# Cross-attention on differences to the last key, its score matmuls waiting bank by bank

## The chip, the cores and the metric

One NeuronCore of a Trainium2 chip runs the whole program. The metric is device time in microseconds (us). The kernel before takes 1032.35 us, the median of 3 runs (1031.74 to 1034.06). PE is TensorE, DVE VectorE, ACT ScalarE, POOL GpSimd, SP the engine that issues the DMAs.

## The reference

A two-layer perceiver on x (64 batches x 32 tokens x 128). Each layer adds a cross-attention over 257 context rows, then a self-attention or comparison, then a feed-forward part. Only the cross-attention is touched by the change; it runs once per layer:

```python
q = split_heads(x_norm @ Wq.T + bq)      # 16 heads of 8
k = split_heads(ctx @ Wk.T + bk)         # 257 keys
v = split_heads(ctx @ Wv.T + bv)
attn = softmax(einsum('bhqd,bhkd->bhqk', q, k) / sqrt(8))
out = einsum('bhqk,bhkd->bhqd', attn, v) @ Wo.T + bo
```

The softmax does not change when one vector is subtracted from all keys of a batch, and since its weights sum to one, sum p (v - v_last) + v_last is the same as sum p v.

## The kernel before

Tokens are taken in G = 16 groups of 128 (BG = 4 batches of 32 tokens). Each batch has KM = 256 keys in two blocks of 128 (KB = 2), and a last key, the 257th, which is handled apart. Heads are taken in NC = 4 chunks of 4 heads: chunk c uses the rows 32c to 32c+31 of TensorE and writes the score bank c. Every engine runs its own hand-written list: a function `body` for a group g, in a hardware loop over the middle groups and written out for the first and the last ones. Semaphores alone tie the lists together. `body` at g works on group g and finishes group g-1.

For batch b of a group, in the names of the code:

- SP loads ctxT[:, b] (128 KB, one buffer for each b); `kv` multiplies it by Wk and Wv into the bank KVB; `k_copy` (ACT) and `v_copy` (DVE) empty it.
- POOL's `q_blocks` spreads the queries over a block-diagonal q_bd and copies the last key, computed once for all batches into kl_all, into column 256 of kT.
- `scores` (L287) is four matmuls, one per chunk, each with 32 rows of the array, into four banks. It waits once for all four exponentials of the batch before (`exp_sb` at NC * n).
- `maxes` (DVE, L519) takes each bank's negative maximum, `exps` (ACT, L443) the exponential with its row sum, 257 columns wide.
- `turn` (L294) transposes the probabilities of a key block into ONE (copied by DVE) or TWO (copied by ACT); `pv` (L307) multiplies them with v_key, using 32 columns of the array for each chunk, into OTB.
- Once per group: `rec_blocks` and `rec_T` turn the reciprocal sums into rT; `last` (POOL), `last_T` (PE, L325, ACT copies plT) and `last_values` (PE, L332, with vl_bd built by POOL, L652) add the last key's values to OTB. For them q_proj also multiplies vl_in by Wv (L263) and DVE copies vl. Then `scale_out` (DVE, L555), `own_heads` (POOL, L661 and L664), `project_out` (PE, L339) and `update` (DVE, L562), the last step of a group.

A 32-row piece, a 32-column piece and the whole array are three ways to divide TensorE; the lists change between them some dozen times in a group.

## Time and profile before

| what | value |
|---|---|
| median of 3 runs | 1032.35 us |
| profiled execution, own time | 1032.15 us |
| its span | 1030.3 us |
| granted TensorE clock, mean | 0.899 |
| busy: PE / weight loads / DVE / ACT / POOL | 900.1 / 600.1 / 704.6 / 731.8 / 349.8 us |
| cross-attention, layer 0 and layer 1 | about 5.6 to 260.0 us and 629.6 to 887.1 us |

Busy times are sums over the program. Matmuls overlap, so for the pace of PE the distance from the start of one block to the start of the next is read, not a block's length. An engine that is idle less than the others bounds only the stage in which it is so.

### The profile page before, as it was taken

What the parts mean: (1) busy time and instruction counts of PE and PEld (TensorE: products, weight loads), DVE (VectorE), ACT (ScalarE), POOL (GpSimd) and SP (SyncE); (2) the same over time, 40 slices, a digit from 0 to 9 for tenths busy, and PEclk for the clock granted to TensorE, in tenths of its full rate; (3) what the DMA queues carried; (4) which work ended last, traced back from release to release, by engine and by line L of the source; (5) the groups of instructions that cost most, each with busy time, mean ns of one, the idle gap of its engine ahead of it and who ended that gap; (6) DMA issues with size and microseconds to landing.
All of it is one profiled execution on the core that took longest, in us unless ns stands there. A gap on an engine that the chain in (4) does not pass through costs nothing. (4 is left out here: it accounts for less than half of the span.)

```text
span 1030.3 us, 28625 instructions
## 1 busy us (share of the span) xinstructions
PE 900.1 (87%) x8424; PEld 600.1 (58%) x8426; DVE 704.6 (68%) x2031; ACT 731.8 (71%) x2053; POOL 349.8 (34%) x814
## 2 busy tenths in 40 slices
PE   6999999998788857999999997999999999793443
PEld 4777777776577732344443434777777777451111
DVE  4777777777588846555555442777777777586886
ACT  4888888886255525898888974888888888333555
POOL 3444535443567621110011001344544444331110
PEclk9999999999699967999999998999999999755555
DMA  6111111110000000000000000111111110000000
GB/s 217 37 36 36 31 37 34 36 36 22 1 1 0 0 1 1 1 1 1 2 1 1 2 1 17 33 35 36 36 36 36 33 34 15 1 1 0 1 20 21
DMA packets 23553, 22.84 MB, mean 22 GB/s; under 512 B 2240, under 2 KB 22848, under 8 KB 23376
## 3 DMA queue, kind: packets, MB, share of 16 engines
q1 hardware_dynamic: 23504, 22.22, 7.2%
q8 instruction: 26, 0.43, 0.2%
q14 instruction: 23, 0.19, 0.1%
HBM read 21.16 MB, written 1.05 MB: 22 GB/s over the span
## 5 line engine op out<-in xcount | busy, mean ns | idle before, releaser
L443 ACT ACTIVATE probs<-scores_ps,neg_max 128x257 f32<-128x257 f32 x512 | 237.7, 476 | 24.2 <-DVE neg_max L519 22.6
L519 DVE TENSOR_REDUCE neg_max<-scores_ps 128x1 f32<-128x257 f32 x512 | 183.4, 416 | 27.2 <-PE scores_ps L287 24.9
L223 POOL TENSOR_SCALAR veps<-mv 128x1 f32<-128x1 f32 x96 | 21.5, 224 | 369.3 <-DVE mv L217 369.1
L294 PE MATMUL bank<-cols_first,probs 128*128 128x128 f32 x1024 | 143.1, 277 | 1.3 <-DVE x_all L562 0.7
L1150 ACT ACTIVATE probs<-scores_ps 128x512 f32<-128x512 f32 x205 | 111.5, 616 | 23.2 <-PE scores_ps L1052 18.9
L294 PEld LDWEIGHTS bank<-cols_first,probs 128*128 128x128 f32 x1024 | 114.4, 141 | 19.7 <-issue 16.8
L443 ACT ACTIVATION_READ_ACCUMULATOR probs<-scores_ps,neg_max 128x1 f32 x512 | 104.8, 205 | 0.0
L287 PE MATMUL scores_ps<-kT,q_bd 32*128 32x257 f32 x1024 | 92.8, 432 | 5.2 <-ACT probs L443 5.2
L1052 PE MATMUL scores_ps<-xw,disp 32*128 32x512 f32 x410 | 85.3, 651 | 0.0
L652 POOL TENSOR_TENSOR vl_bd<-vl,last_mask 16x512 f32<-16x512 f32 x32 | 40.3, 1258 | 95.1 <-PE bank L332 95.1
L1061 PE MATMUL bank<-probs,combT 128*32 128x512 f32 x512 | 65.2, 602 | 0.6 <-ACT probs L1150 0.6
L630 POOL TENSOR_TENSOR q_bd<-qT,cols_first 128x128 f32<-128x128 f32 x128 | 51.5, 402 | 37.0 <-ACT qT L428 20.8
L531 DVE COPY pT<-bank 128x512 f32<-128x512 f32 x64 | 44.0, 688 | 25.9 <-PE bank L294 25.9
L450 ACT COPY pT<-bank 128x512 f32<-128x512 f32 x64 | 37.5, 586 | 30.5 <-PE bank L294 30.5
L1052 PE MATMUL bank<-xw,disp 32*128 32x512 f32 x102 | 57.5, 643 | 0.0
L225 POOL TENSOR_TENSOR rstd<-veps,pow_half 128x1 f32<-128x1 f32 x96 | 54.6, 569 | 8.0
L287 PEld LDWEIGHTS scores_ps<-kT,q_bd 32*128 32x128 f32 x1024 | 40.6, 185 | 28.0 <-issue 24.9
L531 DVE COPY pT_odd<-bank 128x512 f32<-128x512 f32 x64 | 43.9, 686 | 12.3 <-PE bank L294 12.2
L1465 PE MATMUL scores_ps<-identb,f_xq 128*128 128x128 bf16 x16 | 4.6, 287 | 49.3 <-DVE f_xq L1547 49.3
L644 POOL TENSOR_TENSOR rec_b<-row_rec,cols_first 128x512 f32<-128x512 f32 x32 | 33.6, 1049 | 30.6 <-DVE row_rec L526 30.5
L275 PEld LDWEIGHTS bank<-cols_last,ctxT 128*128 128x128 f32 x256 | 40.5, 199 | 3.8
L275 PEld LDWEIGHTS bank<-cols_first,ctxT 128*128 128x128 f32 x256 | 40.1, 198 | 3.7
(223 smaller groups left out, 2096.0 us busy)
## 6 DMA issues: line engine op xcount, KB each, us to landing
ctxT<-in_ctx_main SPq DMA_DIRECT2D x128, 128.0 KB, 2.0
cols_last<-in_cols_last SPq DMA_DIRECT2D x1, 1057.0 KB, 9.6
x_all<-in_x SPq DMA_DIRECT2D x1, 960.0 KB, 7.0
cols_moe<-in_cols_moe SPq DMA_DIRECT2D x1, 769.0 KB, 6.4
cols_self<-in_cols_self SPq DMA_DIRECT2D x1, 646.0 KB, 8.1
out_x<-x_all SPq DMA_DIRECT2D x1, 512.0 KB, 2.9
out_x<-x_all SPq DMA_DIRECT2D x1, 384.0 KB, 2.6
cols_first<-in_cols_first SPq DMA_DIRECT2D x1, 371.0 KB, 3.0
```

What stands on the lines that cost most here:

```text
L225: pool.tensor_tensor(rstd[:], veps[:], pow_half[:], ALU.pow).then_inc(s["ln_rstd"], 1)
L275: mm = pe.matmul(KVB[:, KM + k * D:KM + (k + 1) * D], ctxT[:, b, k * P:(k + 1) * P], W["wv"][:], start=True, stop=True)
L287: pe.matmul(bank[c][:, 0:KM + 1], q_bd[own, b].rearrange("p h q -> p (h q)"), kT[own, b, :], start=True, stop=True).then_inc(s["s_mm"], 1)
L294: mm = pe.transpose(PTB[k][:, c * P:(c + 1) * P], probs[:, b, c, k * P:(k + 1) * P], ident[:])
L443: nc.scalar.activation(probs[:, b, c, :], bank[c][:, 0:KM + 1], ACT.Exp, bias=neg_max[:, b, c:c + 1], scale=1.0, accum_out=row_sum[:, b, c ...
L519: dve.tensor_reduce(neg_max[:, b, c:c + 1], bank[c][:, 0:KM + 1], AX.X, ALU.max, negate=True).then_inc(s["mx_sb"], 1)
L531: dve.tensor_copy(probsT[b % 2][:, 0].rearrange("p c q -> p (c q)"), ONE[:, :]).then_inc(s["pt0_sb"], 1)
L630: pool.tensor_tensor(q_bd[:, b], qT[:, b * S:(b + 1) * S].unsqueeze(1).broadcast_to([P, HC, S]), head_mask[:].unsqueeze(2).broadcast_to([P ...
L652: pool.tensor_tensor(vl_bd[0:BG * NC], vl[:].unsqueeze(1).broadcast_to([BG * NC, BG, D]), last_mask[:].rearrange("p (b d) -> p b d", b=BG) ...
L1052: pe.matmul(RING[n % len(RING)][:, :], disp[own, g % 2, k * P:(k + 1) * P], xw[own, g % 2], start=True, stop=True).then_inc(s["m_h_mm"], 1)
L1061: mm = pe.matmul(bank[7][32 * b:32 * b + 32, :], combT[:, g % 2, k, 32 * b:32 * b + 32], h_act[:, k % 2, b], start=(k == 0), stop=(k == NK ...
L1150: nc.scalar.activation(h_act[:, k % 2, b], RING[n % len(RING)][:, :], ACT.Gelu).then_inc(s["m_h"], 1)
```

## The change

The context is replaced by its difference to the last row. POOL subtracts ctx_last from each ctxT[:, b] in place (`difference`, four per group), and `kv` now waits for that (`ctx_df`) and not for the load. The last key's projected difference is zero, so column 256 of kT is the bias alone, written once per layer; the last key still has its score column and its part of the row sum. Its value is added by POOL at the end of own_heads as vl_all (one number per feature and batch), for which own_heads has one more step (oP). All that served the last key's values goes: `vl_input`, `last`, `last_T`, `last_blocks`, `last_values`, `vl_copy`, vl's matmul and the load of last_mask. v_copy is a plain copy now, without the bias.

In `scores` each matmul waits for its own bank's exponential alone, and the lists of all four engines are put into a new order. LayerNorm's statistics are taken two groups ahead.

```diff
             def q_proj(g):
-                n = G * l + g
                 pe.wait_ge(s["ln_xnT"], TURNS[ph] + g + 1)
-                pe.wait_ge(s["vlin"], n + 1)
-                pe.matmul(ONE[0:BG * NC, P:P + D], vl_in[:].rearrange("p b c -> p (b c)"), W["wv"][:],
-                          start=True, stop=True)
+                if not (isinstance(g, int) and g == 0):
+                    pe.wait_ge(s["pt0_sb"], BG * (G * l + g - 1) + 2)
...
-                pe.wait_ge(ctx_ld[b], 16 * (G * l + g + 1))
+                pe.wait_ge(ctx_df[b], G * l + g + 1)
...
-                pe.wait_ge(s["exp_sb"], NC * n)
                 for c in range(NC):
                     own = slice(32 * c, 32 * c + 32)
+                    if not (isinstance(g, int) and g == 0 and b == 0 and l == 0):
+                        pe.wait_ge(s["exp_sb"], NC * (n - 1) + c + 1)
...
-            def last_T(g):
...
-            def last_values(g):
...
-            def body(g, prev, cur, more):
+            def body(g, prev, cur, more, far):
                 n = BG * (G * l + g)
                 if cur:
                     scores(g, 0)
                 if prev:
+                    pv(g - 1, 2)
                     pe.wait_ge(s["pt0_sb"], n - 1)
                     turn(g - 1, 3, 0)
-                    pe.wait_ge(s["pt1_sb"], n - 1)
-                    turn(g - 1, 3, 1)
                 if cur:
                     kv(g, 2)
                 if prev:
+                    pe.wait_ge(s["pt1_sb"], n - 1)
+                    turn(g - 1, 3, 1)
                     rec_T(g - 1)
-                    pv(g - 1, 2)
-                    pv(g - 1, 3)
                 if cur:
                     scores(g, 1)
-                if prev:
-                    last_T(g - 1)
-                if cur:
+                    kv(g, 3)
                     pe.wait_ge(s["r_sb"], G * l + g)
                     turn(g, 0, 0)
-                    kv(g, 3)
+                    pe.wait_ge(s["pt1_sb"], n)
+                    turn(g, 0, 1)
                 if prev:
-                    last_values(g - 1)
-                if cur:
-                    pe.wait_ge(s["plt_sb"], G * l + g)
-                    turn(g, 0, 1)
-                    scores(g, 2)
+                    pv(g - 1, 3)
                 if more:
                     norm_T(g + 1)
                 if cur:
+                    scores(g, 2)
+                    pe.wait_ge(s["pt1_sb"], n + 1)
+                    turn(g, 1, 1)
+                    pe.wait_ge(s["pt0_sb"], n + 1)
+                    if more:
+                        pe.wait_ge(s["ln_xnT"], TURNS[ph] + g + 2)
+                    turn(g, 1, 0)
                     pv(g, 0)
                 if more:
+                    kv(g + 1, 0)
                     q_proj(g + 1)
-                    kv(g + 1, 0)
...
                     scores(g, 3)
                 if prev:
                     pe.wait_ge(s["pt1_sb"], n + (2 if cur else 0))
                     project_out(g - 1)
+                if cur:
+                    if more:
+                        pe.wait_ge(s["qT_sb"], G * l + g + 2)
...
+                    turn(g, 2, 0)
                 if more:
                     kv(g + 1, 1)
                 if cur:
-                    pv(g, 1)
...
                     turn(g, 2, 1)
+                    pv(g, 1)
...
+            def scale_out(g):
...
-                dve.wait_ge(s["lk_mm"], n + 1)
+                dve.wait_ge(s["pv_mm"], BG * (n + 1))
...
+            def difference(g, b):
+
                 n = G * l + g
-                wait_apart(pool, (s["q_mm"], n))
-                pool.tensor_copy(vl_in[:], ctx_last[:, bass.ds(BG * g, BG)].unsqueeze(2).broadcast_to([P, BG, NC])).then_inc(s["vlin"], 1)
+                pool.wait_ge(ctx_ld[b], 16 * (n + 1))
+                pool.tensor_tensor(ctxT[:, b, :], ctxT[:, b, :],
+                                   ctx_last[:, bass.ds(BG * g + b, 1)].broadcast_to([P, KM]), ALU.subtract).then_inc(ctx_df[b], 1)
...
                 pool.wait_ge(s["oh_sb"], n + 1)
+                pool.tensor_tensor(oP[:], oH[:, :, 0], oH[:, :, 1], ALU.add).then_inc(s["op_sb"], 1)
+                pool.wait_ge(s["op_sb"], n + 1)
                 pool.wait_ge(s["out_mm"], n)
-                pool.tensor_tensor(oS[:], oH[:, :, 0], oH[:, :, 1], ALU.add).then_inc(s["ot_sb"], 1)
-
-            def body(g, prev, cur, more):
+                pool.tensor_tensor(oS[:], oP[:], vl_all[:, bass.ds(BG * g, BG)].unsqueeze(2).broadcast_to([P, BG, S]),
+                                   ALU.add).then_inc(s["ot_sb"], 1)
+
+            def body(g, prev, cur, more, far):
                 if prev:
-                    last(g - 1)
                     rec_blocks(g - 1)
+                    own_heads(g - 1)
+                else:
+                    ln_pow(pool, ph, 1)
                 if more:
-                    vl_input(g + 1)
-                    ln_pow(pool, ph, g + 1)
+                    difference(g + 1, 1)
+                    difference(g + 1, 2)
+                    q_blocks(g + 1, 0)
+                if far:
+                    ln_pow(pool, ph, g + 2)
                 if cur:
-                    last_blocks(g)
+                    add_bias(pool, ph, g, r_x[l]["bo"])
+                if far:
+                    difference(g + 2, 0)
+                if more:
+                    q_blocks(g + 1, 1)
+                    q_blocks(g + 1, 2)
+                    difference(g + 1, 3)
+                    q_blocks(g + 1, 3)
```

What PE runs from its second block of scores on, in the middle loop before (one instruction to a row, "waits" are the semaphores; REGISTER_ALU and ISA rows only set a register or wait):

```order
L287 MATMUL scores_ps<-kT,q_bd 128x257 [waits exp_sb]
L287 MATMUL scores_ps<-kT,q_bd 128x257 x3
L325 MATMUL bank<-cols_first,p_last 16x128 [waits plast,pt1_sb]
L292 REGISTER_ALU [waits r_sb]
L294 MATMUL bank<-cols_first,probs 128x128 [waits exp_sb]
L294 MATMUL bank<-cols_first,probs 128x128 x3
L271 REGISTER_ALU [waits ctx_ld3]
L273 MATMUL bank<-ctxT,cols_first 128x256 [waits v_sb,kT_sb]
L275 MATMUL bank<-cols_first,ctxT 128x128 x2
L332 MATMUL bank<-plT,vl_bd 128x128 [waits vlbd,plt_sb]
L332 MATMUL bank<-plT,vl_bd 128x128 x3
L294 MATMUL bank<-cols_first,probs 128x128 [waits exp_sb,plt_sb]
```

and in the same place now:

```order
L283 MATMUL scores_ps<-kT,q_bd 128x257 [waits exp_sb]
L282 REGISTER_ALU
L283 MATMUL scores_ps<-kT,q_bd 128x257 [waits exp_sb]
L266 REGISTER_ALU [waits ctx_df3]
L268 MATMUL bank<-ctxT,cols_first 128x256 [waits v_sb,kT_sb]
L270 MATMUL bank<-cols_first,ctxT 128x128 x2
L290 MATMUL bank<-cols_first,probs 128x128 [waits exp_sb,r_sb]
L290 MATMUL bank<-cols_first,probs 128x128 x3
L290 MATMUL bank<-cols_first,probs 128x128 [waits exp_sb,pt1_sb]
L290 MATMUL bank<-cols_first,probs 128x128 x3
L295 REGISTER_ALU
L303 MATMUL bank<-pT_odd,v_key 32x128 [waits v_sb,pt1_sb,pt0_sb]
```

The last key's transpose and its four value matmuls are gone, the two halves of turn 0 stand together, group g-1's last pv comes behind them, and each score matmul of the loop has a register step and a wait of its own.

POOL in the middle loop, around own_heads, before:

```order
L652 TENSOR_TENSOR vl_bd<-vl,last_mask 16x512 [waits lk_mm,vl_sb]
L242 ISA [waits x_moved,x_upd]
L242 TENSOR_TENSOR xb<-x_all,row_first 128x128
L661 TENSOR_TENSOR oH<-oT 128x256 [waits ot_sb,om_sb]
L664 TENSOR_TENSOR oS<-oH 128x128 [waits out_mm,oh_sb]
L629 ISA [waits qT_sb]
L630 TENSOR_TENSOR q_bd<-qT,cols_first 128x128 [waits s_mm]
L633 ISA
L633 COPY kT<-kl_all 128x1
```

and now, from the loop's start:

```order
L593 TENSOR_TENSOR rec_b<-row_rec,cols_first 128x512 [waits rt_mm]
L603 TENSOR_TENSOR oH<-oT 128x256 [waits ot_sb,om_sb]
L605 TENSOR_TENSOR oP<-oH 128x128 [waits oh_sb]
L608 ISA [waits out_mm,op_sb]
L608 TENSOR_TENSOR oS<-oP,vl_all 128x128
L575 ISA
L576 ISA [waits ctx_ld1]
L576 TENSOR_TENSOR ctxT<-ctxT,cols_first 128x256
L576 ISA [waits ctx_ld2]
L576 TENSOR_TENSOR ctxT<-ctxT,cols_first 128x256
L584 ISA [waits qT_sb]
L585 TENSOR_TENSOR q_bd<-qT,cols_first 128x128 [waits s_mm]
```

own_heads comes straight behind rec_b, with one step more, and behind it stand the differences, of which the row of ctx_ld1 waits for a load; the 16x512 product is gone.

## Rows read from the trace of the kernel before

**Rows 1.** The page, part 1: busy time and share of the span by engine.
```profile
PE 900.1 (87%) x8424; PEld 600.1 (58%) x8426; DVE 704.6 (68%) x2031; ACT 731.8 (71%) x2053; POOL 349.8 (34%) x814
```

**Rows 2.** Windows, one group: busy us of PE, PEld, DVE, ACT, POOL.
```profile
112.03:126.97 14.94, 14.94 (x173) 11.76 (x173) 11.56 (x31) 12.80 (x45) 7.03 (x18) 1.00 0.12 35
724.00:739.01 15.01, 15.01 (x177) 11.75 (x174) 11.56 (x32) 12.82 (x45) 7.02 (x18) 1.00 0.14 35
```

**Rows 3.** Source view of L562, layer 0; ns, first and last start us.
```profile
L562 DVEq FUSED_REGOPS  x14: 64/64/64, 40.0 to 234.2; - x14
```

**Rows 4.** Timeline of PE in one group: start us, length us, what runs.
```profile
134.43 0.60 PE L318 MATMUL bank<-cols_first,rec_b 128*128 128x128 f32 x4
134.96 0.64 PE L307 MATMUL bank<-pT,v_key 128*32 128x128 f32 x16
135.42 0.62 PE L307 MATMUL bank<-pT_odd,v_key 128*32 128x128 f32 x16
135.97 0.72 PE L287 MATMUL scores_ps<-kT,q_bd 32*128 32x257 f32 x8
136.62 0.28 PE L325 MATMUL bank<-cols_first,p_last 128*16 128x128 f32 x1
136.73 0.60 PE L294 MATMUL bank<-cols_first,probs 128*128 128x128 f32 x4
137.17 0.60 PE L273 MATMUL bank<-ctxT,cols_first 128*128 128x256 f32 x2
...
138.04 1.06 PE L332 MATMUL bank<-plT,vl_bd 128*128 128x128 f32 x8
138.94 0.60 PE L294 MATMUL bank<-cols_first,probs 128*128 128x128 f32 x4
...
140.88 0.39 PE L263 MATMUL bank<-cols_first,vl_in 128*16 128x128 f32 x2
141.20 0.49 PE L265 MATMUL bank<-xnT,cols_first 128*128 128x128 f32 x2
```

**Rows 5.** Timeline: one block of scores to its last exponential.
```profile
128.43 0.72 PE L287 MATMUL scores_ps<-kT,q_bd 32*128 32x257 f32 x8
...
129.16 1.42 DVE L519 TENSOR_REDUCE neg_max<-scores_ps 128x1 f32<-128x257 f32 x4
...
131.34 0.21 ACT L443 ACTIVATION_READ_ACCUMULATOR probs<-scores_ps,neg_max 128x1 f32 x1
```

**Rows 6.** Groups by shape on POOL: busy us, mean ns, idle before.
```profile
L652 POOL TENSOR_TENSOR vl_bd<-vl,last_mask 16x512 f32<-16x512 f32 x32 | 40.3, 1258 | 95.1 <-PE bank L332 95.1
L644 POOL TENSOR_TENSOR rec_b<-row_rec,cols_first 128x512 f32<-128x512 f32 x32 | 33.6, 1049 | 30.6 <-DVE row_rec L526 30.5
L661 POOL TENSOR_TENSOR oH<-oT 128x256 f32<-128x256 f32 x32 | 22.9, 715 | 7.8 <-DVE oT L555 7.8
...
L633 POOL COPY kT<-kl_all 128x1 f32 x112 | 20.8, 185 | 0.0
```

**Rows 7.** Timeline of PE's weight loads, mixture-of-experts stage.
```profile
520.58 0.19 PEld L1052 LDWEIGHTS scores_ps<-xw,disp 32*128 32x128 f32 x3 [0.17 <-ACT probs L1150]
...
521.65 0.16 PEld L1061 LDWEIGHTS bank<-probs,combT 128*32 128x32 f32 x8 [0.76 <-ACT probs L1150]
...
523.23 0.49 PEld L1052 LDWEIGHTS scores_ps<-xw,disp 32*128 32x128 f32 x8 [0.17 <-issue]
524.48 0.63 PEld L1076 LDWEIGHTS bank<-cols_moe,chT 128*128 128x128 f32 x5 [0.76 <-issue]
```

**Rows 8.** Source view of L284: a register step of PE's sequencer, ns.
```profile
L284 PEldq ALU_OP  x112: 36/36/42, 26.4 to 861.2; - x112
```

**Rows 9.** Timeline, end of layer 0: copy of rT, then the scaling.
```profile
254.05 0.58 ACT L456 COPY rT<-bank 128x512 f32<-128x512 f32 x1 [0.75 <-PE bank L318]
...
256.77 0.69 DVE L555 TENSOR_TENSOR oT<-bank,rT 128x512 f32<-128x512 f32 x1 [3.80 <-PE bank L332]
```

**Rows 10.** Tile view of ctxT: its 128 loads.
```profile
DMA to landing us min/median/max: 1.9/2.0/8.9
```

**Rows 11.** Source view of L233: DVE's normalisation, ns min/median/max.
```profile
L233 DVE TENSOR_SCALAR xn<-x_all,mv,rstd x80: 336/341/499, 4.3 to 1013.2; 128x128 f32 x60, 128x128 f32<-128x128 f32 x20
```

More of the change, by code:

```diff
@@ L563, in update, with body @@
                                   ALU.add).then_inc(s["x_upd"], 1)
[L565 removed]
+            def body(g, prev, cur, more, far):
                 spare = l == 0 and cur and not more
+                first = not prev
                 if prev:
```

191 lines of the change are left out of this document (64 added, 127 removed).

## The prediction

> **What bounds the kernel now.** I read the page's busy shares first, then the cross-attention stages alone, since the change touches nothing else. Over the program PE is busy 87% [rows 1], which says little. In one group of layer 0 it says more: of 14.94 us PE is busy 14.94, ACT 12.80, DVE 11.56, POOL 7.03 [rows 2]. Layer 1 runs the same lists, and I treat it alike. The groups are as regular as clockwork: the register step ahead of `update` runs 14 times from 40.0 to 234.2 us, so 13 distances of 14.94 us [rows 3]. PE's busy time is modelled and could hide short waits, so I took its timeline of one group and read the distance from the start of each block to the start of the next [rows 4]. The reader sees blocks that follow without a gap: the same four transposes cost 0.44 us (136.73 to 137.17) when more full-array work follows and 0.53 (134.43 to 134.96) when the array's division changes behind them; the same pv costs 0.46 and then 0.55 for that reason. So 0.09 us is the price of a change of division, and PE is what sets the 14.94 us.
>
> There is a second ring close by: scores, maxima, exponentials, next scores into the same four banks. From the start of a block of scores (128.43) to the end of its last exponential's sum (131.34 + 0.21) it takes 3.12 us [rows 5], four times 12.5 us a group. It is below PE's 14.94, but a PE list that is cut by more than 2 us would meet it.
>
> **The change, part by part.** PE loses three pieces for each group, read as distances [rows 4]: `last_T` 0.11 (136.62 to 136.73), `last_values` 0.90 (138.04 to 138.94), and vl's matmul with the hole behind it 0.32 (140.88 to 141.20). Together 1.33 us. The new order changes the array's division 14 times a group and not 13, counted in the two bodies, since pv of batches 2 and 3 no longer stand side by side: +0.09. 14.94 - 1.33 + 0.09 = 13.70 us.
>
> Does something else reach 13.70 first? I laid the new list out with the old distances: a block of scores 0.65 (135.97 to 136.62), kv 0.87 (137.17 to 138.04), four transposes 0.44, pv 0.55 with the change behind it [rows 4]; the q and output projections I take at 0.32 each, the distance of the matmul pair at 140.88, and the single `norm_T` at 0.11 + 0.09. Between the starts of the score blocks that gives
>
> - scores 0 to 1: 0.65 + 0.55 + 0.44 + 0.87 + 0.44 + 0.53 = 3.48
> - scores 1 to 2: 0.65 + 0.87 + 0.44 + 0.53 + 0.55 + 0.20 = 3.24
> - scores 2 to 3: 0.65 + 0.44 + 0.53 + 0.55 + 0.87 + 0.32 = 3.36
> - scores 3 to 0: 0.65 + 0.32 + 0.44 + 0.87 + 0.53 + 0.55 = 3.36
>
> in sum 13.44; the 0.26 to 13.70 are slower first blocks and short waits that the 14.94 holds as well. All four exceed the 3.12 of the ring, the tightest by 0.12. With one wait for the whole batch that would be thin. With a wait for each bank only the fourth matmul needs the whole 3.12, and the first is free three exponentials earlier. So the bank-wise wait is what lets PE keep 13.70; it gains nothing by itself.
>
> What that wait costs: in the loop each of the four matmuls now has a register step ahead of it. Such a step takes 36 ns [rows 8]. Below: nothing, where the sequencer runs ahead of the array. Above: three more steps in sequence for each block of scores; taken as 0.1 us each (the step and the hand-over to the wait, an estimate, about three times the row), 0.3 a block, 1.2 a group. The nearest case is a group of four row-tiled matmuls in the expert stage that have a wait each: with all four ready the next block starts 1.07 us behind (520.58 to 521.65), with the weight loads drawn out to 0.49 us by a late one 1.25 (523.23 to 524.48) [rows 7]. The four still overlap, and the block grows only by what the last one is late. I take 0.1 a group: **13.8 us**.
>
> ACT loses one small copy, DVE the vl copy; both stay under 12.8 us and so below 13.8 [rows 2]. v_copy as a plain copy of the same 256 columns I cost at no difference.
>
> POOL gains four differences (128x256, one operand a single column) and oP, and loses the 16x512 product, at 1.26 us its longest operation [rows 6]. A difference is bounded by oH, 0.72 us for 128x256 with two full inputs, and by rec_b, 1.05 us for 512 columns; it is nearest to oH, so 0.72. oP (128 columns) lies between a copy of one column, 0.19, and oH [rows 6]; I take 0.45. Six copies of 1 to 16 columns go (four into kT, p_last, vl_in), 0.19 each. POOL's work is then 7.03 - 1.26 - 1.1 + 0.45 + 2.9 = 8.0 us of 13.8: free in sum. It is not free in order. SP still loads ctxT[:, b] behind the kv before; it lands 2.0 us after issue [rows 10], then comes the difference, and the whole period of 13.8 us is there for both. But the difference stands in POOL's queue behind own_heads, and behind it wait q_blocks (for scores) and rec_b (for rec_T). Chain: from rec_T to the end of batch 3's pv PE has 0.53 + 0.65 + 0.87 + 0.44 + 0.53 + 0.55 = 3.57; the scaling on DVE takes 0.69 [rows 9]; then comes all of POOL's work, 8.0 us, with rec_b last. Total 12.3, and 0.4 for hand-overs between engines (an estimate: four at 0.1, which is what vl's 0.32 leaves over its two passes of 0.11), 12.7 us. The cover is 1.1 us, and it is gone at a difference of 1.0 us.
>
> Ends of a layer: at the tail nothing covers the chain last_T, plT, last values. rT is ready at 254.63, but the scaling starts at 256.77 [rows 9]. It now needs only pv and rT, so up to 2.1 us earlier; oP gives back 0.5. I take 1.5 us for each layer. At the start of layer 0 the first reloads of ctxT land up to 8.9 us after issue, behind the weights [rows 10]; POOL now stands at difference(1, 0) ahead of LayerNorm's power for group 1, and I charge 0.7 us for that.
>
> Sum against the profiled execution's own time, 1032.15 us (span 1030.3; the median of the runs is 1032.35, the same within 0.2): 28 steady groups (14 a layer, the first and last left out) at 1.14 us are 31.9; tails 3.0; start -0.7. 1032.15 - 31.9 - 3.0 + 0.7 = 998 us. A difference under 0.2%, 2 us, can't be told from no change here.
>
> On the port that DVE and POOL share: DVE's 128x128 normalisation takes 0.34 us at best and typically, 0.50 at most [rows 11], so a little blocking exists. The Trainium skill ("SBUF — State Buffer", "Who interferes with whom") says that a VectorE `tensor_scalar` in a two-port mode and a GpSimd operation exclude each other for the whole instruction. No row here shows a full block. By the rule each group's normalisation could stand behind a whole difference; at 0.72 us, mostly covered by v_copy's wait for pv, I would add about 0.1 us a group, 1001 us in all.
>
> **The rivals.**
>
> *PE paces the group as laid out* (the forecast): 13.5 to 14.0 us, so 28 x (1.44 to 0.94) + 2.3 = 43 to 29 us less, 989 to 1004. Chance 0.62.
>
> *POOL's chain or a late semaphore takes over in part.* A difference of 1.05 us gives 12.7 + 4 x 0.33 = 14.0; a second ring, through q's copy and q_blocks, is about as long as PE's own list (some 13.4 by the same prices, the copy's wait for ACT taken at 0.6). With hand-overs between engines that I count at nothing, 14.0 to 14.6 us: 1004 to 1020. For it: four engines in one tight order. Against it: 1.1 us of cover. Chance 0.18.
>
> *The score matmuls come apart*: register steps in full, 1.2 us a group. 13.70 + 1.2 = 14.9: 28 x 0.04 + 2.3 = 3 us less, 1029. Against it is the group at 523.23 [rows 7]. Chance 0.05.
>
> *Slower*: POOL becomes the pace. 12.7 + 4 x (d - 0.72) passes 14.94 at d = 1.28 us, as long as the 16x512 product [rows 6], which has as many elements in a row as two differences. At d = 1.5 the group is 15.8: 28 x 0.86 - 2.3 = 22 us more, 1054. The reasons would be an in-place operation or blocking at the shared port. Against it: the 32 operations of POOL over 128x256 take 0.715 us in the mean [rows 6]. Chance 0.07.
>
> *The change does not do what it says*: 14.94 was held by a ring that I did not see and the removed work was cover, so nothing moves but the tails: 1029 to 1034. Chance 0.04.
>
> *Better than laid out*: some of the short waits in the 14.94 go as well and POOL and DVE keep up, below 989. Chance 0.04.
>
> **How the numbers follow.** The time is the forecast's 998. The range 989 to 1017 holds the first case and most of the second, about 0.78. Faster: 0.62 + 0.18 + 0.04, and 0.05 from the cases around 1029: 0.89. Slower: 0.08. Same: 0.03.
>
> **What would show it.** Distances of `update` of 13.8 us; on PE no L325, L332 and L263 of old and the rest in unchanged distances; a score block still 0.65 to its successor; POOL near 8 us a group and differences of 0.6 to 0.75 us; DVE and ACT under 12.8. Wrong would be: score matmuls of one block that start over 0.1 us apart with all banks free; rec_T or a q_bd that PE waits for (POOL); weight loads of kv behind a difference; exponentials behind late maxima, so that the ring of 3.12 us grows past 3.4.

## The result, and the profile after

| | median of the runs, us | lowest to highest | ratio to before (95%) |
|---|---|---|---|
| before, same chip | 1033.0 (4 runs) | 1031.7 to 1034.1 | |
| after | 1021.7 (4 runs) | 1019.3 to 1024.0 | 0.9891 (0.9862 to 0.9920) |
| forecast | 998 | 989 to 1017 | |

The change made the kernel faster by 1.1%, a third of what I had forecast, and the time fell outside my range. The profiled execution took 1019.25 us; its span is 1017.4 us, at a granted clock of 0.900 in the mean, against 1030.3 and 0.899 before.

The page says little again: PE is still the busiest engine by far, and its busy time fell by 15.6 us where the span fell by 12.9.

```profile
PE 884.5 (87%) x8074; PEld 582.1 (57%) x8074; DVE 707.0 (69%) x1999; ACT 721.6 (71%) x2021; POOL 368.4 (36%) x756
```

One group of layer 0 and one of layer 1, in the view by windows (length of the stretch, then busy us of PE, PEld, DVE, ACT, POOL, the granted clock, DMA):

```profile
114.42:129.01 14.59, 14.52 (x162) 11.22 (x163) 11.69 (x31) 12.52 (x44) 7.55 (x16) 1.00 0.13 36
708.00:722.65 14.65, 14.57 (x172) 11.29 (x161) 11.67 (x31) 12.51 (x44) 7.54 (x16) 1.00 0.12 36
```

Against [rows 2] the group is 0.35 us shorter, not 1.14. ACT, DVE and POOL lie where I had put them, below 13.8. The register step ahead of `update` gives the same period over the layer, (216.9 - 41.7) / 12 = 14.60 us, where [rows 3] gave 14.94:

```profile
L515 DVEq FUSED_REGOPS  x13: 57/57/64, 41.7 to 216.9; - x13
```

So the place to look is PE's list. This is its timeline for one group (start, length, what runs; distances are from start to start, as in [rows 4]):

```profile
128.21 0.72 PE L283 MATMUL scores_ps<-kT,q_bd 32*128 32x257 f32 x8
128.85 0.49 PE L320 MATMUL bank<-cols_first,oS 128*128 128x128 f32 x2
...
130.50 0.60 PE L290 MATMUL bank<-cols_first,probs 128*128 128x128 f32 x4
131.03 0.65 PE L303 MATMUL bank<-pT_odd,v_key 128*32 128x128 f32 x16
131.74 1.03 PE L283 MATMUL scores_ps<-kT,q_bd 32*128 32x257 f32 x8
132.70 0.65 PE L303 MATMUL bank<-pT,v_key 128*32 128x128 f32 x16
...
135.62 0.72 PE L283 MATMUL scores_ps<-kT,q_bd 32*128 32x257 f32 x8
136.26 0.70 PE L268 MATMUL bank<-ctxT,cols_first 128*128 128x256 f32 x2
136.80 0.61 PE L270 MATMUL bank<-cols_first,ctxT 128*128 128x128 f32 x4
...
139.04 0.92 PE L283 MATMUL scores_ps<-kT,q_bd 32*128 32x257 f32 x8
139.90 1.10 PE L290 MATMUL bank<-cols_first,probs 128*128 128x128 f32 x8
```

The blocks of scores (call them S0 to S3 by batch) are not alike. S3 at 128.21 and S1 at 135.62 still take 0.64 us to their successor, as before. S0, the first block of the loop's body, takes 0.96 (131.74 to 132.70) and S2 0.86 (139.04 to 139.90). And the values ahead of S0 take 0.71 to it (131.03 to 131.74), where such a block took 0.55. That is 0.31, 0.21 and 0.16 us a group that my sum did not have.

What PE's sequencer did meanwhile is in the source view of the score matmuls' wait (L282: number, ns, first and last start). Around S0, and then around S1:

```profile
L282 PEldq ALU_OP  x3: 32/32/36, 131.8 to 132.0; - x3
```

```profile
L282 PEldq ALU_OP  x3: 32/32/32, 135.1 to 135.3; - x3
```

Both times three register steps, 0.11 us apart. Ahead of S1 they are over 0.3 us before the block begins at 135.62, under the transposes of the reciprocals. Ahead of S0 they fall inside the block, between its own matmuls. The record of a step is 32 ns long (36 in [rows 8]), but the next comes only 0.11 us later. At S0 the sequencer is late because it has first to close the loop (L159, same view, around 131):

```profile
L159 PEldq ALU_OP  x1: 32/32/32, 131.0 to 131.0; - x1
...
L159 PEldq COMPARE_BRANCH  x1: 215/215/215, 131.1 to 131.1; - x1
L159 PEldq FUSED_REGOPS  x1: 50/50/50, 131.4 to 131.4; - x1
```

From 131.0 on these and two more steps take 0.7 us, and the block of values that hides them is 0.57 us long.

The spans add up as follows (us, from the starts of the 16 updates of each layer; "between" reaches from the last update of layer 0 to the first matmul of layer 1).

| | before | after | difference |
|---|---|---|---|
| layer 0: to its first update | 40.9 | 41.9 | +1.0 |
| 12 steady distances | 179.3 | 175.3 | -4.0 |
| last three distances | 39.6 | 39.6 | 0 |
| between | 369.8 | 368.3 | -1.6 |
| layer 1: to its first update | 38.9 | 35.6 | -3.3 |
| 12 steady distances | 180.2 | 175.8 | -4.4 |
| last three distances | 38.2 | 37.7 | -0.4 |
| behind layer 1 | 143.5 | 143.4 | -0.1 |

The 1.6 us between the layers lie where the code of the two kernels is the same. In the trace's clock records the granted clock stood at half for 50 us of that stretch before and for 41 us after (means 0.93 and 0.94), so they can't be put down to the shorter lists.

### The profile page after: what moved, and what is told of

Read it like the earlier page. It is cut to its first block and busy times, and to the rows that moved or that the text cites. A ratio compares the mean times of both kernels' runs of the same rounds, so it can differ in the third digit from the quotient of the medians.

```text
span 1017.4 us, 27640 instructions
## 1 busy us (share of the span) xinstructions
PE 884.5 (87%) x8074; PEld 582.1 (57%) x8074; DVE 707.0 (69%) x1999; ACT 721.6 (71%) x2021; POOL 368.4 (36%) x756
## 5 line engine op out<-in xcount | busy, mean ns | idle before, releaser
L290 PE MATMUL bank<-cols_first,probs 128*128 128x128 f32 x1024 | 147.8, 277 | 0.8 <-DVE x_all L515 0.8
L283 PE MATMUL scores_ps<-kT,q_bd 32*128 32x257 f32 x1024 | 111.5, 431 | 2.1
L603 POOL TENSOR_TENSOR oH<-oT 128x256 f32<-128x256 f32 x32 | 23.2, 726 | 194.6 <-DVE oT L508 194.6
L500 DVE COPY v_key<-bank 128x256 f32<-128x256 f32 x128 | 54.3, 424 | 49.9 <-PE bank L270 32.8
L576 POOL TENSOR_TENSOR ctxT<-ctxT,cols_first 128x256 f32<-128x256 f32 x128 | 77.0, 613 | 9.7 <-DMA ctxT<-in_ctx_main 9.7
L283 PEld LDWEIGHTS scores_ps<-kT,q_bd 32*128 32x128 f32 x1024 | 58.0, 184 | 24.8 <-ACT probs L420 9.9
L413 ACT ACTIVATE kT<-bank,cols_first 128x256 f32<-128x256 f32 x64 | 30.4, 474 | 20.6 <-DVE v_key L500 20.2
L268 PE MATMUL bank<-ctxT,cols_first 128*128 128x256 f32 x128 | 43.2, 420 | 1.8 <-ACT kT L413 1.8
```

The costliest lines, as they stand in the source:

```text
L283: pe.matmul(bank[c][:, 0:KM + 1], q_bd[own, b].rearrange("p h q -> p (h q)"), kT[own, b, :], start=True, stop=True).then_inc(s["s_mm"], 1)
L290: mm = pe.transpose(PTB[k][:, c * P:(c + 1) * P], probs[:, b, c, k * P:(k + 1) * P], ident[:])
L500: dve.tensor_copy(v_key[:, b].rearrange("p k d -> p (k d)"), KVB[:, KM:KM + KB * D]).then_inc(s["v_sb"], 1)
L576: pool.tensor_tensor(ctxT[:, b, :], ctxT[:, b, :], ctx_last[:, bass.ds(BG * g + b, 1)].broadcast_to([P, KM]), ALU.subtract).then_inc(ctx_d ...
```

## The experiments

Four theories stood at the start. *A*: the register steps of the bank-wise waits cost PE time where its sequencer has no lead over the array. *B*: the ring of scores, maxima and exponentials sets the pace, and the bank-wise waits are needed. *C*: the time is lost to other late semaphores. And from the prediction, that POOL's chain with the differences takes over. "Before" in the ratios is always the kernel before, run on the same chip.

**One wait in place of four** (`e1_one_wait`).

```diff
+                at_least(pe, "exp_sb", NC * n)
                 for c in range(NC):
                     own = slice(32 * c, 32 * c + 32)
-                    if not (isinstance(g, int) and g == 0 and b == 0 and l == 0):
-                        pe.wait_ge(s["exp_sb"], NC * (n - 1) + c + 1)
```

> The changed kernel with one wait for the whole batch of exponentials ahead of the four score matmuls, as before the change; nothing else is undone. Theory A (the register steps ahead of the four waits pull the matmuls apart and delay the block at the seam of the loop): blocks S0 and S2 go back from 1.0 and 0.9 us to about 0.65, and the group from 14.59 to about 14.05 us, 28 x 0.54 = 15 us less than the 1021.7 of the changed kernel, about 1006. Rival B (the ring of scores, maxima and exponentials sets the pace, so that the banks are needed one by one): slower than the changed kernel, since each block now waits for a fourth exponential, 14.8 us or more a group, 1027 or more. Rival C (neither; late semaphores of other kinds): within 3 us of 1021.7.

Measured: 1006.6 us, ratio 0.9758 (0.9734 to 0.9782). All four blocks take 0.65 us again, and the period is (209.5 - 40.6) / 12 = 14.07 us:

```profile
L514 DVEq FUSED_REGOPS  x13: 57/57/64, 40.6 to 209.5; - x13
```

A holds; B is dead in this order, and C is not needed. With the wait undone alone, the change is worth 25 us and not 11. The block of values ahead of S0 still takes 0.70 us (126.72 to 127.42):

```profile
126.72 0.64 PE L302 MATMUL bank<-pT_odd,v_key 128*32 128x128 f32 x16
127.42 0.72 PE L282 MATMUL scores_ps<-kT,q_bd 32*128 32x257 f32 x8
128.06 0.64 PE L302 MATMUL bank<-pT,v_key 128*32 128x128 f32 x16
```

**No register steps at all** (`e2_unrolled`), and the same for the kernel before (`e3_before_unrolled`).

```diff
-            with eng.Fori(1, G - 2) as g:
-                body(g, True, True, True, True)
+            if eng.engine == mybir.EngineType.PE:
+                for g in range(1, G - 2):
+                    body(g, True, True, True, True)
+            else:
+                with eng.Fori(1, G - 2) as g:
+                    body(g, True, True, True, True)
```

> The changed kernel with the groups written out on PE in place of its loop, so that each wait has a constant and PE has no register step in the steady groups; the bank-wise waits stay. Theory A: all that the steps cost comes back, the group at 13.9 us and the time at about 1002. Rival B: the ring sets the pace, nothing moves, 1020 to 1022. Rival C: same as B. If it comes out above 1022, a program of more instructions costs PE something of its own.

> The kernel before with the groups written out on PE in place of its loop. It shows what the register steps cost where each block has one wait. Theory A in my form (the steps are hidden where the sequencer runs ahead of the array): 14.94 us a group hardly moves, to 14.8 at the least, 1028 to 1032. If all register steps cost PE time whatever stands around them: 14.4 or less, 1017 or below.

Measured: 1005.0 us, ratio 0.9727 (0.9706 to 0.9749), and 1033.1, ratio 0.9996 (0.9980 to 1.0012). The four waits are still there in the first; without register steps they cost nothing. The usual distance is 13.92 us, but the mean of the twelve is 14.00: in four groups of layer 0 POOL waits 0.7 to 1.1 us for a context load, some 2 us over the program. The median lies 3 us above the 1002 that I expected, and can hardly be told from the 1006.6 of one wait. The values ahead of S0 are back at 0.57 us (124.94 to 125.51):

```profile
124.94 0.64 PE L307 MATMUL bank<-pT_odd,v_key 128*32 128x128 f32 x16
125.51 0.72 PE L287 MATMUL scores_ps<-kT,q_bd 32*128 32x257 f32 x8
126.16 0.65 PE L307 MATMUL bank<-pT,v_key 128*32 128x128 f32 x16
```

So the period of 14.60 falls into 13.92 of PE's own blocks, 0.53 for the bank-wise waits' steps (14.60 - 14.07) and 0.15 for the loop's seam and its like (14.07 - 13.92). The control shows that the old order, with its register steps and one loop, lost nothing to them in layer 0 (14.93 us a group without the loop, 14.94 with it) and little in layer 1 (14.94 against 15.01).

**The steps without their use** (`e6_steps_only`).

```diff
+                at_least(pe, "exp_sb", NC * n)
                 for c in range(NC):
                     own = slice(32 * c, 32 * c + 32)
-                    if not (isinstance(g, int) and g == 0 and b == 0 and l == 0):
-                        pe.wait_ge(s["exp_sb"], NC * (n - 1) + c + 1)
+                    if c and not (isinstance(g, int) and g == 0 and b == 0 and l == 0):
+                        pe.wait_ge(s["exp_sb"], NC * (n - 1) + c)
```

> The changed kernel with one wait for the whole batch ahead of a block of scores, and behind it three more waits for the second to fourth matmul whose counts are computed in registers as before but are long since reached. Steps without any use for them. Theory A: as slow as the changed kernel or a little slower, 1020 to 1024, the group at 14.6. Rival (what costs is waiting for the single banks, because each matmul then follows its own exponential): as fast as the kernel with one wait, 1005 to 1008.

Measured: 1021.5 us, ratio 0.9888 (0.9862 to 0.9915), a period of 14.59 us. Here every bank is free before the first matmul starts, and the blocks come apart all the same, S0 and S2 and not S1 and S3:

```profile
130.41 0.72 PE L284 MATMUL scores_ps<-kT,q_bd 32*128 32x257 f32 x8
133.92 1.04 PE L284 MATMUL scores_ps<-kT,q_bd 32*128 32x257 f32 x8
137.81 0.72 PE L284 MATMUL scores_ps<-kT,q_bd 32*128 32x257 f32 x8
141.24 0.93 PE L284 MATMUL scores_ps<-kT,q_bd 32*128 32x257 f32 x8
```

With the two runs above this closes the square: bank waits without steps are free, steps without bank waits cost all of it.

**Where a step costs** (`e9_banks_1_3`, `e10_banks_2`): bank-wise waits for batches 1 and 3 only, and, with `(2,)` in place of `(1, 3)`, for batch 2 only.

```diff
+                if b not in (1, 3):
+                    at_least(pe, "exp_sb", NC * n)
                 for c in range(NC):
...
-                    if not (isinstance(g, int) and g == 0 and b == 0 and l == 0):
+                    if b in (1, 3) and not (isinstance(g, int) and g == 0 and b == 0 and l == 0):
```

> The changed kernel with bank-wise waits for the scores of batches 1 and 3 only, and one wait for the whole batch for 0 and 2. Theory A in its sharper form: a step costs only where PE's sequencer has no lead. Ahead of S1 and S3 stand whole blocks of transposes or projections that the sequencer has issued already, so its steps are free there: as fast as the kernel with one wait throughout, 14.07 us a group, 1005 to 1008. Rival (each step costs wherever it stands; the distances of the four blocks only happened to differ): half of the 0.53 us a group stays, 14.3, 1013 to 1015.

> The changed kernel with bank-wise waits for the scores of batch 2 only. Ahead of S2 stand only the values of batch 3 and one transpose, and the sequencer comes to the block as late as the array. From the block in the changed kernel (0.86 us to its successor in place of 0.65): 0.21 us a group over the kernel with one wait, 14.28, 28 x 0.21 = 6 us over 1006.6, 1011 to 1014. Rival (steps are free wherever the block is not first in the loop, so that all of the 0.53 sits at the seam): 1005 to 1008.

Measured: 1010.1 us, ratio 0.9795 (0.9770 to 0.9820), and 1013.4, ratio 0.9822 (0.9803 to 0.9840). The second came as forecast, 14.30 us a group: S2 alone costs 0.23. The first lies between my two expectations, at 14.19. S1 is free, but S3, free in the changed kernel, now costs 0.12 (its block is 0.84 us long at 123.56, S1's 0.72 at 130.77):

```profile
123.56 0.84 PE L285 MATMUL scores_ps<-kT,q_bd 32*128 32x257 f32 x8
127.20 0.72 PE L285 MATMUL scores_ps<-kT,q_bd 32*128 32x257 f32 x8
130.77 0.72 PE L285 MATMUL scores_ps<-kT,q_bd 32*128 32x257 f32 x8
```

What S3 lives on is lost or won at S2. The sequencer's wait for q's projection, the block ahead of S3, runs 0.5 us before that block in the changed kernel and in `e10_banks_2`, where S2 comes apart, and 0.3 us before it here and in `e1_one_wait`, where S2 is whole; S0 has no part in it: in `e10_banks_2` S0 is whole, and the lead is there. How a stall at S2 leaves the sequencer that lead is not shown. A step's price belongs to the place and to what happened ahead of it, not to the block.

**The same waits in the old order** (`e5_before_banks`): the kernel before, with the four waits of the change in `scores`.

> The kernel before with the bank-wise waits of the change and nothing else: four waits of rising count in place of one for each block of scores. Theory A (a register step with each wait pulls the four matmuls apart where PE's sequencer has no lead): slower. Its loop also begins with a block of scores, and another stands behind short work, so 0.3 to 0.55 us a group, 15.2 to 15.5, and 1032 becomes 1040 to 1048. Rival (the steps cost only in the new order, where the sequencer has less lead, or the bank-wise wait pays for itself in the old one): 1029 to 1034.

Measured: 1031.4 us, ratio 0.9989 (0.9971 to 1.0008). My expectation fell. Twelve more register steps a group cost the old order nothing. Its loop begins with scores too, but behind eight transposes, 1.03 us of work, and S1 stands behind two blocks of values, not one. Its steps for S1, in the same view, and PE around them:

```profile
L287 PEldq ALU_OP  x3: 32/32/32, 120.1 to 120.3; - x3
```

```profile
120.00 0.62 PE L308 MATMUL bank<-pT_odd,v_key 128*32 128x128 f32 x16
120.55 0.72 PE L288 MATMUL scores_ps<-kT,q_bd 32*128 32x257 f32 x8
```

They are over at 120.3, a quarter of a microsecond before the block. So it is the pair that costs: the bank-wise waits, and the new order, which splits the two blocks of values and puts one of them, 0.57 us long, ahead of S0 and of S2.

**What the removal is worth by itself** (`e4_before_no_last`, `e12_no_last_banks`): the kernel before without `last_T`, `last_values`, vl's matmul and their helpers on the other engines, in the old order with one wait, and then with the bank-wise waits. Both leave the last key's values out of the result.

```diff
-                if prev:
-                    last_T(g - 1)
...
-                if prev:
-                    last_values(g - 1)
-                if cur:
-                    pe.wait_ge(s["plt_sb"], G * l + g)
+                    pe.wait_ge(s["pt1_sb"], n)
                     turn(g, 0, 1)
```

> The kernel before, in its own order and with its one wait for a batch, without the work on the last key's values (their transpose, the four matmuls, vl's matmul, and what the other engines do for them); this part of the attention is left out of the result. It prices the removal alone. By the distances on PE, 1.33 us a group: 13.6 us, 37 us and 3 for the ends less than 1032, 992. If the ring of a single wait (3.12 us and hand-overs for each block) comes up first, the distances between score blocks stop at about 3.4 us and the group at 13.8 to 14.2, 998 to 1010. If PE's order was not the bound: above 1020.

> The old order without the work on the last key's values (1010.3 us, 14.53 a group; that part of the attention is left out of the result), now with the bank-wise waits. In it the distance from S1 to S2 had stopped at 3.18 us, at the ring of scores, maxima and exponentials, where PE's blocks alone ask for 2.5 to 2.7. If the wait for single banks opens the ring, as my prediction said, S1 to S2 falls by 0.3 to 0.5 us and the steps cost nothing in this order: 14.1 us, 997 to 1002. If the four banks come free only as fast as the four exponentials run (about 0.5 us each), or the sequencer has no lead behind the removed work: 1008 to 1013.

Measured: 1010.3 us, ratio 0.9791 (0.9769 to 0.9814), and 1011.1, ratio 0.9804 (0.9782 to 0.9825), both 14.53 us a group. PE's list is 1.33 us shorter, but the group only 0.41. PE now waits ahead of S2, and DVE shows why:

```profile
132.18 0.72 PE L284 MATMUL scores_ps<-kT,q_bd 32*128 32x257 f32 x8
...
135.36 0.72 PE L284 MATMUL scores_ps<-kT,q_bd 32*128 32x257 f32 x8 [0.56 <-ACT probs L432]
```

```profile
132.91 1.42 DVE L506 TENSOR_REDUCE neg_max<-scores_ps 128x1 f32<-128x257 f32 x4 [0.61 <-PE scores_ps L284]
134.40 0.42 DVE L525 TENSOR_TENSOR v_key<-bank,row_first 128x256 f32<-128x256 f32 x1
134.74 0.34 DVE L233 TENSOR_SCALAR xn<-x_all,mv,rstd 128x128 f32 x1
134.99 0.68 DVE L518 COPY pT<-bank 128x512 f32<-128x512 f32 x1
135.59 0.68 DVE L542 TENSOR_TENSOR oT<-bank,rT 128x512 f32<-128x512 f32 x1
136.19 1.41 DVE L506 TENSOR_REDUCE neg_max<-scores_ps 128x1 f32<-128x257 f32 x4
```

S1 to S2 stops at 3.18 us, near the ring's 3.12 of [rows 5]. With the bank-wise waits the first matmul of S2 does start 0.64 us earlier (117.20 to 119.74 is 2.54 us), but the block only gets longer, 1.33 us, and its maxima start 4.01 us behind S1 as they do here (136.19 - 132.18): DVE is busy without a gap from S1's maxima to S2's. To open the ring at PE's end gave nothing. With the new order, which spreads the four blocks evenly, the group takes 14.07 (`e1_one_wait`): it is what makes the removal pay.

**Is the difference covered?** (`e7_diff_twice`)

```diff
                 pool.wait_ge(ctx_ld[b], 16 * (n + 1))
+                pool.tensor_tensor(twice[:, b], ctxT[:, b, :],
+                                   ctx_last[:, bass.ds(BG * g + b, 1)].broadcast_to([P, KM]), ALU.subtract)
```

> The kernel with one wait for a batch (1006.6 us, 14.07 a group), and on POOL each difference is preceded by the same operation into a tile that nobody reads: 4 x 0.61 = 2.45 us more on POOL for each group. By the chain that I laid out (rec_T to the scaling to oH 5.0 us, oH to the end of rec_b 8.2 us in the profile of the unrolled kernel, 13.2 in all) the slack is 0.9 us, and the group becomes 13.2 + 2.45 = 15.6 us: 28 x 1.55 = 43 us more, 1050. Rival (POOL idles 5.8 us a group ahead of oH, so it has room for it): 1006 to 1010.

Measured: 1042.8 us, ratio 1.0096 (1.0068 to 1.0125), 15.26 us a group. The chain is real, and idle time ahead of oH is no slack:

```profile
130.76 0.73 POOL L605 TENSOR_TENSOR oH<-oT 128x256 f32<-128x256 f32 x1 [5.12 <-DVE oT L508]
...
139.84 1.07 POOL L595 TENSOR_TENSOR rec_b<-row_rec,cols_first 128x512 f32<-128x512 f32 x1
```

```profile
140.97 0.33 PE L314 MATMUL bank<-cols_first,rec_b 128*128 128x128 f32 x1 [1.01 <-POOL rec_b L595]
```

From oH to the end of rec_b it is 10.15 us and PE waits 1.01 for it. I had it 0.3 too long: back to back an operation of 0.61 us comes every 0.57, and 0.23 us of a wait inside the chain was absorbed. With the differences done once, POOL is 0.8 us from setting the pace of a 14.07 us group.

**The ends of the layers** (`e8_unrolled_tail`, `e11_head`, `e13_ends`, `e14_ends_by_two`, `e15_after_ends`). Here is PE at the end of layer 0 in the changed kernel:

```profile
248.42 0.64 PE L303 MATMUL bank<-pT,v_key 128*32 128x128 f32 x16 [0.72 <-DVE pT L493]
248.99 1.09 PE L290 MATMUL bank<-cols_first,probs 128*128 128x128 f32 x8
250.70 0.66 PE L314 MATMUL bank<-cols_first,rec_b 128*128 128x128 f32 x4 [0.61 <-POOL rec_b L593]
252.57 0.65 PE L303 MATMUL bank<-pT_odd,v_key 128*32 128x128 f32 x16 [1.21 <-issue]
255.92 0.77 PE L320 MATMUL bank<-cols_first,oS 128*128 128x128 f32 x2 [2.70 <-POOL oS L608]
```

The last body keeps the order of the loop. The values of batch 2 stand first and wait for a copy, the transposes wait behind them, and the values of batch 3 stand behind the reciprocals, while ACT copies rT ahead of the probabilities that they need. From the last block of scores to the last update it takes 13.7 us (layer 1: 12.8), before it was 12.4 (10.9). The first try, `e8_unrolled_tail`: groups written out on PE, one wait, and in the last body the values of batch 3 ahead of the reciprocals, on ACT too.

> A candidate: groups written out on PE, one wait for a batch, and in the last body of each layer the values of batch 3 ahead of the transposes of the reciprocals, on PE and in ScalarE's copies alike. The steady groups as in the unrolled kernel, 13.92 us; the last distance of updates 9.4 us or less in place of 10.6 to 10.9, 1.2 us for each layer: 1002 to 1003 against 1005.0. If the tail's end hangs on the reciprocals and not on the values: 1005.

Measured: 1004.6 us, ratio 0.9727 (0.9698 to 0.9756). The last distance fell to 10.1 us, not 9.4, and the time by nothing that can be told from the 1005.0.

`e11_head`: the start of layer 0. In the changed kernel POOL stands there 8.2 us in front of a context load, with the power for group 1 behind it, and PE waits 2.3 us for the normalised tokens.

```profile
18.68 0.61 POOL L576 TENSOR_TENSOR ctxT<-ctxT,cols_first 128x256 f32<-128x256 f32 x1 [8.21 <-DMA ctxT<-in_ctx_main]
19.26 0.22 POOL L220 TENSOR_SCALAR veps<-mv 128x1 f32<-128x1 f32 x1
```

```diff
                 else:
                     ln_pow(pool, ph, 1)
+                    difference(1, 0)
...
             difference(0, 3)
-            difference(1, 0)
...
-            for name in REST_LOADS:
+            for i, name in enumerate(REST_LOADS):
+                ctx_loads(0, i + 1, False)
                 load(sp, name, "w_rest")
```

> A candidate on top of the unrolled kernel with the mended tail (1004.6 us). On POOL the difference for batch 0 of group 1 comes behind the power for group 1's LayerNorm and not ahead of it, and SP spreads the four loads of late weights over the first four groups' context loads. In the changed kernel POOL waited 8.2 us there and PE 2.3 us for the normalised tokens. Expected: the first update at 39 us or less and not at 40.9 to 42.1, 1001 to 1003. If the start is bound by something else (the chain from q's copy to q_bd): 1004 to 1006.

Measured: 1004.1 us, ratio 0.9726 (0.9699 to 0.9752). The first update of the profiled run came at 38.7 us as expected, but the sum of the runs shows no gain that can be told.

`e15_after_ends`, `e13_ends`, `e14_ends_by_two`: the whole old order in the last body, alone in the changed kernel, on top of the candidate, and on top of it with two groups a turn. The first two pieces of the diff are PE's, the third is ScalarE's, the last VectorE's, where the call moved from the end of the body before.

```diff
                 if prev:
-                    pv(g - 1, 2)
+                    if cur:
+                        pv(g - 1, 2)
                     pe.wait_ge(s["pt0_sb"], n - 1)
                     turn(g - 1, 3, 0)
...
                     rec_T(g - 1)
+                    if not cur:
+                        pv(g - 1, 2)
+                        pv(g - 1, 3)
...
-                if prev:
+                if prev and cur:
                     rec_T(g - 1)
                     pt_copy(g - 1, 3)
+                elif prev:
+                    pt_copy(g - 1, 3)
+                    rec_T(g - 1)
...
+                if l == 0 and not cur:
+                    slot_scale(dve)
```

> The changed kernel as it is (1021.7 us, bank-wise waits and loop) with the last body of each layer alone mended as described for the candidate. It prices the step of my prediction on the ends by itself. From the last block of scores to the last update the changed kernel took 13.7 and 12.8 us, the kernel before 12.4 and 10.9, where I had forecast 1.5 less for each. Theory (the order in the last body): 11 and 10 us, 5 less in all, 1017. Rival: 1021.

> A candidate on top of the kernel with the mended head (1004.1 us, groups written out). In the last body of each layer PE keeps the old order, both transposes of batch 3, then the reciprocals, then the values of batches 2 and 3; ScalarE copies the probabilities first; and in layer 0 VectorE scales the slot weights behind the reciprocals and not ahead of them. From the first matmul of the last block of scores to the last update it took 12.0 and 11.5 us (layers 0 and 1). Theory: it is the order that the change gave this body, and it falls to what the old order without the last key takes (10.4 and 9.1) plus 0.5 for the third addition, 10.9 and 9.6: 3 us less in all, 1001. Rival (the ends hang on the chain reciprocals to scaling, whatever the order of the rest): 1004.

> The same as the candidate with mended ends, but PE keeps a loop, two groups a turn, in place of 13 groups written out. In the written-out form some groups took 14.2 to 14.5 us, with a context load landing late; if these are fetches of the longer program, they go (7 x 0.35 = 2.5 us), and the seam comes back once in two groups (0.14 x 14 = 2 us): 1000 to 1001.5, the same as the written-out one within the measurement.

Measured: 1016.9 us, ratio 0.9832 (0.9808 to 0.9857); 1002.9, ratio 0.9708 (0.9687 to 0.9728); and 998.0, ratio 0.9659 (0.9637 to 0.9680). The first is what the theory said: from the last scores to the last update 11.4 and 10.6 us, 4.5 less in all, and 4.8 us in the medians. In the second the ends took 10.2 and 9.6 us, 3.6 less in all where I had forecast 3, but its median is only 1.2 us under the 1004.1. The last came out below its expectation of 1000 to 1001.5; it is the fastest version that I ran, 3.4% under the kernel before. The written-out program loses time in some groups to context loads that land late, up to 1.1 us in front of POOL's difference:

```profile
153.33 0.61 POOL L586 TENSOR_TENSOR ctxT<-ctxT,cols_first 128x256 f32<-128x256 f32 x1 [1.14 <-DMA ctxT<-in_ctx_main]
```

From 41 to 250 us the larger queue of instruction fetches moved 20 packets there, 6 in the version with two groups a turn, and 3 in the changed kernel (and 20 in `e3_before_unrolled`, where no load was late, so that the packets alone don't show the cause); with two groups a turn no steady group of layer 0 takes more than 14.10 us, where the written-out one has some of 14.4. But in the sum over a layer that is only 0.3 to 0.5 us. In the two profiled runs the spans differ by 2.8 us, and 2.5 of it lie between layer 0's last update and layer 1's first matmul, where the code is the same. What differs there is the granted clock. This is one stretch between the same two instructions of VectorE, with the same 139 matmuls, first in the written-out version, where the granted clock is 0.65 in the mean, then with two groups a turn, where it is 0.76:

```profile
341.00:366.30 25.30, 14.98 (x139) 10.72 (x138) 9.74 (x27) 5.85 (x13) 8.00 (x16) 0.65 0.00 1
```

```profile
341.60:364.20 22.60, 12.25 (x139) 8.48 (x134) 9.73 (x28) 5.92 (x13) 8.00 (x16) 0.76 0.00 1
```

The stretch takes 25.3 and 22.6 us, which is the whole difference. The clock is in the medians too. Of the last version's five runs three had a mean granted clock of 0.903 or 0.904 and took 996.4 to 998.0 us, two 0.896 or 0.898 and took 1000.4 and 1001.2; the written-out one had 0.895 to 0.897 in four of five. So of the 4.9 us between the medians about 2 go with the clock. Why the clock was granted differently stays open.

## Why the prediction was wrong

*What bounds the kernel.* Half right. PE's list sets the group, its blocks follow without a gap, and after the change the distances of unchanged blocks are those of [rows 4]. But "PE is what sets the 14.94" hid that the next bound was close: the old order without the last key's work stops at 14.53 (`e4_before_no_last`), on DVE's queue and the ring.

*PE loses 1.33, gains one change of division, 13.70 us.* Nearly right. Without register steps the new list takes 13.92. The missing 0.22 are first blocks behind a change of division, which the sum of 13.44 and the 0.26 did not hold in full: in the trace of `e2_unrolled` the first matmul of kv comes 0.32 us ahead of the next after scores or values and 0.22 elsewhere.

*The register steps of the bank-wise waits, taken at 0.1 a group.* This is the step that failed, and it made most of the error: 0.53 us a group, and with the loop's seam 0.68. I had both ends, nothing and 1.2, and three more steps at 0.1 us were right to 0.01. The spacing of 0.11 against a record of 32 ns is what the Trainium skill ("Perfetto Trace Analysis", "Sequencer-only Instruction (DRAIN, etc)") leads one to expect: of such an instruction the profiler reports the execution alone, not the fetch and decode ahead of it or the semaphore work around it; the trace agrees, 0.08 us from step to step are outside the record; how much of that is the issue of the matmul between two steps is not separated. What I chose wrongly was the cover, from [rows 7], four matmuls of which three start together and only the last is late, by 0.18 us. Here each waits for its own register step, so they start 0.11 us apart, the fourth 0.34 us behind the first (131.74 to 132.08), and S0 grows by 0.31. That a block grows by what its last matmul is late was right; how late it would be was not. The case was even a rival, "the score matmuls come apart", at 0.05 and with the full 1.2; the sequencer's lead covers two blocks of four. So the time fell above the range's upper end (1017), between the top of the second case (1020) and that rival (1029), and nothing that I had priced lay there. `e1_one_wait`, `e2_unrolled` and `e6_steps_only` show it from three sides.

*"The bank-wise wait is what lets PE keep 13.70."* Refuted. With one wait the group takes 14.07 and no block of scores waits for a bank. In the old order, where the ring was the bound, it opened nothing (`e12_no_last_banks`).

*ACT and DVE under 12.8.* Right, 12.5 and 11.7. v_copy as a plain copy costs the same 0.42 us, as I took it.

*POOL, 8.0 us of work and a chain of 12.7.* Right in kind. A difference is 0.61 us, not 0.72, and oP 0.46, so POOL is busy 7.55. The chain is 13.2, since from rec_T to oH it takes 5.0 us and not 4.3; the segment from oH to rec_b came out at 8.15 against my 8.0 (all in the trace of `e2_unrolled`). It is covered, by 0.8 us at 14.07 and not by 1.1.

*The shared port.* The normalisation now takes 0.54 us in each group, against 0.34 in [rows 11], beside POOL's work that starts with a difference at 130.56 and a q_bd at 131.13; 0.2 us more, and not on PE's path. By the Trainium skill ("SBUF — State Buffer", "Who interferes with whom") it would stand behind a whole operation of POOL, if it ran in a two-port mode and POOL came first; the trace agrees only in so far as it is drawn out, by a third of a difference's 0.61 us. Which mode it ran in is not shown. A wait that lies ahead of the record would not be seen here.

```profile
L230 DVE TENSOR_SCALAR xn<-x_all,mv,rstd x9: 539/540/547, 101.9 to 218.6; 128x128 f32 x9
```

*Ends, 1.5 us less each.* Wrong in sign: 1.4 and 1.9 us longer from the last scores to the last update. The reading of [rows 9] was right for the removal alone, which shortened it by 2.0 and 1.7 (`e4_before_no_last`). I did not apply the new order to the last body, where the values of batches 2 and 3 stand in front of what the end waits for. `e15_after_ends` gave 4.5 us of it back.

*Start of layer 0, 0.7 us.* The cause was right, POOL behind a late load, and the first update came 1.0 us later. Layer 1 reached its first update 3.3 us earlier, which I had no term for beyond its two steady groups.

By terms, in the profiled run: 24 steady distances gave 8.4 us where 1.14 each would be 27.4, so 19 of the 21 us that are missing lie there, and the rest is the ends, less what layer 1's start and the stages between gave, the latter with the granted clock.

## What to carry to other kernels

A wait against a register's value is two things, a wait and a step of the engine's own sequencer, and the second is paid where the sequencer has no lead. Before adding such waits to PE, count the register, branch and semaphore steps between two blocks of matmuls, take their spacing and not their recorded length, and compare it with the length of the block ahead; a short block behind the back of a loop has no room. Then measure again, since a block that was free can lose its cover when another is mended (`e9_banks_1_3`). When a list is reordered, lay out the first and last bodies as well as the steady one: there the order meets waits that the loop hides.

## What the runs showed of the hardware

- PE's sequencer took one register or semaphore step each 0.09 to 0.14 us in the stretches that I read, where nothing held it up, though a register step's record is 32 to 51 ns long; a loop's branch is recorded with 215 ns.
- Four row-tiled matmuls with a step of 0.11 us between them grew from 0.65 to 0.96 us to their successor; behind a block of 16 small matmuls (0.57 us) the sequencer had no lead left, behind two of them it had (`e5_before_banks`).
- With 13 groups written out on PE the larger queue of instruction fetches moved about 20 packets in 210 us and not 3, and in the same runs single context loads of 128 KB landed up to 1.1 us late for POOL; that the one causes the other is not shown.
- The same 139 matmuls between the layers took 25.3 us at a mean granted clock of 0.65 and 22.6 us at 0.76 (`e13_ends`, `e14_ends_by_two`).
- An operation on POOL over 128x256 with a one-column operand took 0.61 us, less than one with two full inputs (0.73).
